# Non-local block: the first step of the last tile's product from rounded high and low parts

**Profiler page.** The page is one execution under the profiler, slowest core; times in us unless marked ns, Lnnn a source line. Parts: engine busy times, 40 slices in busy tenths (PEclk is TensorE's granted clock), DMA queues, the critical chain, the costliest instruction groups (busy, mean ns, idle before and its releaser), DMA issues.

```text
span 1871.8 us, 23789 instructions
## 1 busy us (share of the span) xinstructions
PE 1866.3 (100%) x8735; PEld 1565.1 (84%) x8735; DVE 1647.5 (88%) x2481; ACT 1335.2 (71%) x920; POOL 1620.8 (87%) x573
## 2 busy tenths in 40 slices
PE   9999999999999999999999999999999999999999
PEld 8888888888888888888888888888888888888887
DVE  6988888888888889898888988988988988988988
ACT  5877777777777777676756767767767777777773
POOL 3999989988998998898888988988988888889887
PEclk9999999999999999999999999999999999999999
DMA  5001101011011020000451000000000000000007
GB/s 182 12 12 36 47 12 36 24 35 35 12 47 36 12 71 12 12 1 12 169 171 52 1 12 12 1 12 12 1 12 12 1 12 12 1 12 7 1 1 281
DMA packets 34946, 67.39 MB, mean 36 GB/s; under 512 B 2832, under 2 KB 21136, under 8 KB 34832
## 3 DMA queue, kind: packets, MB, share of 16 engines
q1 hardware_dynamic: 34544, 65.77, 10.3%
q10 hardware_dynamic: 288, 0.10, 0.0%
HBM read 46.20 MB, written 19.66 MB: 35 GB/s over the span
## 4 chain that ended last, share of the span: by engine, by line
PE 100%; DVE 0%; issue 0%; DVEq 0%
PE y_pair L710 46%; PE pair L710 45%; PE pair L729 2%; PE pair L725 2%; PE pair L777 1%; PE pair L872 1%; PE y_pair L860 0%; PE pair L783 0%; PE y_pair L887 0%; PE pair L756 0%; PE y_pair L902 0%; PE y_pair L893 0%; DVE residual L1253 0%; DVE residual L1259 0%; PE y_pair L777 0%; PE y_pair L783 0%
## 5 line engine op out<-in xcount | busy, mean ns | idle before, releaser
L1127 POOL TENSOR_TENSOR probs_lo<-scores,probs_hi 128x2048 fp32r<-128x2048 f32 (+2 forms) x400 | 1439.2, 3621 | 206.7 <-ACT probs_hi L925 206.7
L1289 DVE TENSOR_SCALAR_CACHE_REDUCE scores<-pair 128x1024 f32<-128x1024 f32 (+1 forms) x692 | 767.8, 1110 | 76.1 <-PE pair L710 2.3
L1301 DVE TENSOR_TENSOR y_sum<-y_pair,y_sum 128x1024 f32<-128x1024 f32 (+1 forms) x682 | 757.6, 1111 | 53.3 <-PE y_pair L710 4.7
L925 ACT ACTIVATE probs_hi<-scores 128x2048 fp32r<-128x2048 f32 (+2 forms) x400 | 607.7, 1521 | 262.9 <-PE y_pair L710 248.4
L968 ACT ACTIVATE scores<-scores,neg_max 128x6400 f32<-128x6400 f32 x99 | 560.3, 5660 | 54.9 <-DVE neg_max L1309 54.9
L710 PE MATMUL pair<-theta_hi,phi_lo 128*128 128x512 f32 (+1 forms) x1293 | 396.4, 382 | 0.0
L710 PE MATMUL pair<-theta_hi,phi_hi 128*128 128x512 f32 (+1 forms) x1293 | 395.7, 381 | 0.0
L710 PE MATMUL pair<-theta_lo,phi_hi 128*128 128x512 f32 (+1 forms) x1293 | 395.7, 381 | 0.0
L710 PE MATMUL y_pair<-probs_hi,g_lo 128*128 128x512 f32 (+1 forms) x1277 | 394.1, 384 | 0.0
L710 PE MATMUL y_pair<-probs_lo,g_hi 128*128 128x512 f32 (+1 forms) x1283 | 393.1, 381 | 0.0
L710 PE MATMUL y_pair<-probs_hi,g_hi 128*128 128x512 f32 (+1 forms) x1277 | 391.6, 382 | 0.0
(11 more groups left out here) (148 smaller groups left out, 784.8 us busy)
## 6 DMA issues: line engine op xcount, KB each, us to landing
stage<-in_x_dram SPq DMA_DIRECT2D x34, 400.0 KB, 4.8
x_group<-in_x_dram SPq DMA_DIRECT2D x24, 512.0 KB, 3.6
kept_theta<-next_theta SPq DMA_DIRECT2D x16, 400.0 KB, 3.2
residual<-in_x_dram SPq DMA_DIRECT2D x8, 800.0 KB, 9.8
out_dram<-residual SPq DMA_DIRECT2D x15, 400.0 KB, 2.8
out_dram<-stage SPq DMA_DIRECT2D x12, 400.0 KB, 5.4
early<-in_x_dram SPq DMA_DIRECT2D x8, 400.0 KB, 9.1
theta_hi<-kept_theta SPq DMA_DIRECT2D x6, 512.0 KB, 4.1
```

The lines of the kernel that those rows point to most:

```text
L925: nc.scalar.activation(probs_hi_of(U, first, last), scores_part(U, first, last), ACT.Copy).then_inc(hi_ready, 1)
L1127: nc.gpsimd.tensor_tensor(probs_lo_of(U, first, last), scores_part(U, first, last), probs_hi_of(U, first, last).bitcast(f32), ALU.subtract ...
L1289: nc.vector.tensor_scalar(scores_part(T, start(j), end(j)), made[:, 0:end(j) - start(j)], 0.0, None, ALU.add, ALU.max, accum_out=step_max[ ...
L1301: added = nc.vector.tensor_tensor(columns_of(y_sum, j), products_of, columns_of(y_sum, j), ALU.add)
```

**Starting point.**

- median of 3 runs: 1872.95 us (1872.93 to 1873.13)
- the profiled execution: 1873.55 us, its span 1871.8 us
- PE busy: 1866.3 us (100% of the span)
- DVE / ACT / POOL busy: 1647.5 / 1335.2 / 1620.8 us
- chain that ended last: PE 100% (rounded), by far the most of it in L710
- mean granted TensorE clock: 1.0

**Computes.**

```python
theta_x = _proj(x, theta_w, theta_b).reshape(b, CI, n).transpose(0, 2, 1)
phi_x = _proj(x, phi_w, phi_b).reshape(b, CI, n)
g_x = _proj(x, g_w, g_b).reshape(b, CI, n).transpose(0, 2, 1)
f = jnp.einsum('bnc,bcm->bnm', theta_x, phi_x)
f_div_C = jax.nn.softmax(f, axis=1)
y = jnp.einsum('bnm,bmc->bnc', f_div_C, g_x)
y = y.transpose(0, 2, 1).reshape(b, CI, h, w)
return _proj(y, W_w, W_b) + x
```

**Modification.** Step 0 of the last tile gets a piece of its own in STEPS_OF and leaves WHOLE. ScalarE so rounds its 1,024 probabilities behind the two scalings of g, GpSimd takes their low part behind g_last_lo and ahead of the low part of step 1, and TensorE makes the step from three parts, with waits on g_ready, hi_ready and lo_ready, where it had the fp32 matmul and a wait on g_hi_ready. The functions are unchanged.

```diff
@@ -238,10 +238,10 @@
         STEPS_OF = {0: ((1,), (2,), (3,), (4,), (5, 6)),
                     TILES: ((0,), (1,), (2,), (3,), (4,), (5, 6)),
                     LAST - 1: ((0,), (1,), (2,), (3,), (4,), (5, 6)),
-                    LAST: ((1,), (2,), (3, 4), (5, 6))}
-
-
-        WHOLE = (0, LAST)
+                    LAST: ((0,), (1,), (2,), (3, 4), (5, 6))}
+
+
+        WHOLE = (0,)
         MERGED_FROM = 4
         Y_SPLIT = (0, 2)
```

**Estimate beforehand.** TensorE was taken to bound the kernel nearly everywhere; 0.35 us saved on PE and its waits for GpSimd's low parts netted +1.45 us, giving 1874.4 us, 0.08% slower. Range 1873.0 to 1875.4 us.

**Outcome.** The edit hardly moved the run time (+0.15%).

| 20 executions each | median us | lowest to highest us |
|---|---|---|
| kernel before | 1873.31 | 1872.75 to 1874.37 |
| changed kernel | 1876.11 | 1874.83 to 1877.84 |

The ratio is 1.0015 (95% interval 1.0009 to 1.0021): 2.80 us slower, where 1.45 us were forecast. The profiled execution took 1875.48 us with a span of 1873.4 us (before 1873.55 and 1871.8). It is one of the quicker ones: 12 of the 20 took 1875.91 us or more.

What follows compares the result with a forecast made beforehand.

Steps and rivals of the forecast that it cites:

- What bounds the kernel there: From the last tile to the end: PE is the chain, so nothing behind gives back or adds to the 1.45 us.
- Where GpSimd's new work goes in its queue: Last tile: GpSimd's added 2.37 us low part makes PE wait twice; outputs of strip 0 begin 1.45 us later.
- What the split form saves on PE: Last tile's step 0: three matmul pairs take 1.38 us, not 1.73 us; 0.35 us saved if nothing waited.
- The clock: After PE's two waits of about 1 us: lower clock to the end, over 0.2% slower; no chance given.
- The other side: Last tile: low parts come in time, leaving only PE's saved 0.35 us, 1872.6 us; no chance given.

**Why the direction was right and the size wrong.**

The main cause of the outcome: GpSimd's program takes the first low part of the probabilities ahead of the low part of g. As step 0 now has a low part, the low part of g, which PE needs for its first matmul, came at 1841.69 us (1841.24 + 0.45) instead of 1838.26 us (1837.80 + 0.46). PE began the step 2.2 us late, idle at a place where it had not waited before. That costs twice: 2.0 us directly, and some 0.7 us in the median through TensorE's clock, which in a part of the executions falls to half for some 3 us behind the idle time.

Point by point:

- **What bounds the kernel there: right.** The forecast took PE for the chain to the end, with nothing behind the place that gives back or adds. What was lost at step 0 arrived whole at the end: 1.99 us at step 1, 1.98 us at the last addition.
- **Where GpSimd's new work goes in its queue: wrong, the first of two steps that failed.** The forecast let GpSimd make the low part of g first, as before, and had PE wait twice for about 0.9 us for low parts of the probabilities. The description of the change says the same of GpSimd's order. The code says otherwise: for every tile whose step 0 is split, lo_part(U, 0) stands ahead of g_part(U), and the last tile had just become one of these. With the low part of g put first, PE waited twice, as forecast (0.74 and 0.68 us by the profile, 0.91 and 0.85 us by the starts of the matmuls); the outputs of strip 0 began 1.56 us later than before, where the forecast had 1.45 us, and at the last addition 1.43 us were lost. That is the forecast's mechanism and nearly its size, for an order that the changed kernel doesn't have. In the order that it has, 1.98 us. At strip 0 the two orders differ by 0.45 us, the length of the subtraction itself: between two low parts it holds up PE's first matmul and, by 0.42 us, also the low part of step 1 (ready 4.64 instead of 4.22 us behind the last matmul of the tile before), so either alone would cost nearly as much. The Trainium skill, "TensorE: Matmul & The Clock Gate", in the section "Architectural detail: the array is 16× 32×32, not 1× 128×128", says that "GPSIMD is per-Q7 strict FIFO"; by that an operation that is ready can't pass one ahead of it. The trace agrees: ScalarE's rounded g was ready near 1837.9 us (1837.48 + 0.39), GpSimd stood idle from there to 1838.90 us, waiting for the probabilities of the low part ahead, and the subtraction that needs only g began at 1841.24 us, right behind the 2.38 us one.
- **What the split form saves on PE: right in kind, a little less in size.** The forecast was 0.35 us for three pairs of split matmuls in place of the fp32 step. Measured from the start of step 0 to the low pair of step 1, it was 0.25 us: 2.65 us before (1842.00 - 1839.35) and 2.40 us after (1844.14 - 1841.74). The first pair behind the idle took 0.57 us to the next, where 0.46 us is the usual distance.
- **The clock: named as a way to be slower and put at nothing in the sum, the second step that failed.** The forecast named a lower clock for the rest of the kernel, behind two waits of about 1 us, as the one way to be more than 0.2% slower, and counted nothing for it because the clock had stayed at 1.0 before. With two such waits (0.74 and 0.68 us) it did stay there; behind the single longer one it fell, and for some 3 us, not for the rest of the kernel. In one execution of the changed kernel the granted clock was 0.50 from about 1843 to past 1846 us, matmul pairs went from 0.46 to 0.85 us apart, and the end came 1.37 us later than in an execution without it. With useless matmuls in the wait, so that PE started step 0 just as late but was not idle, the median fell by 0.66 us to 2.10 us over the kernel before. In the kernel before, with the fp32 step kept and only held back by 2.26 us through GpSimd's order and PE's wait, the clock fell to 0.50 too and the median rose by 3.66 us. The same page of the Trainium skill, "TensorE: Matmul & The Clock Gate", "Part 1: The HAM clock gate", gives the gate two states, 1.2 and 2.4 GHz; the windows agree, with 0.50 and 1.00 and mixed values only where a window holds the change.
- **The other side.** That the low parts come in time and 0.35 us is gained didn't happen; GpSimd worked without a gap from 1838.90 to 1850.90 us and was what PE waited for.
- **What took the time out of the range.** Counted from the forecast's 1872.95 us, the right order alone gives 1874.9 us, still inside the range that ended at 1875.4 us. It is the clock, and the 0.36 us by which the kernel before itself took longer in its 20 executions (1873.31 us), that carry the median to 1876.11 us.

In sum, for the executions on one chip: 1.21 us is left when the low part of g comes first, 0.89 us more comes with GpSimd's order (2.10 - 1.21), and 0.66 us more with the clock (2.76 - 2.10). By the traces the first two are 1.43 and 0.55 us. The medians are of 11 executions each and the intervals of their ratios are about 1.6 us to either side, so their parts are good in order and rough in size; those of the traces are the better measure. By the spans of the same executions, without what lies outside the profiled span, the three rises are 1.1, 0.7 and 0.8 us. Outside it lie 1.80 us on average in the kernel before and 2.00 us in each of the three kernels with the split step: 0.2 us that belong to no step named here and whose cause stays open. So it is in part chance that the 2.10 us of the medians come so near to the 2.0 us of the traces. How often the clock falls can't be read from the runs, as there is one trace of each set of executions.

**What to carry to other kernels.**

When work is added to an engine that takes its instructions in order, write down its new sequence from the code and see which small, early operand now stands behind the big new one: here a 0.45 us subtraction, needed by all seven steps, went behind a 2.38 us one, and putting it first again took 0.55 us off the trace. Look for the gap that it used before: made while the engine waited anyway it cost nothing, between two big operations it costs its whole length. When PE has been busy without a gap, price a new wait of about 2 us twice, once as itself and once as a chance of half clock behind it (1.4 us when it happens, here). A profiled execution is one draw: where its time lies at the edge of the others, look for what it lacks before explaining the median with it.

**What was not expected of the hardware.**

An idle time of PE of 2.2 us, behind more than 1,800 us of nearly unbroken work, is enough for the granted clock to fall from 1.00 to 0.50, and not in every execution: the changed kernel shows it in one trace (1876.70 us) and not in the other (1875.48 us). The fall comes late. In that trace the wait ended at 1841.52 us, and the clock was still 1.00 in the window to 1842 us and 0.97 in the one to 1843 us, so the matmuls that pay for the wait are not the first ones behind it. Two waits of about 0.7 us each, in the kernel with the low part of g first, showed no fall in their one trace (1.00 over 1840 to 1870 us) nor in the mean clock of any of 11 executions (1.000).
